# Fixed engine queues from merged streams, paired value products, and another order of VectorE's passes in a three-layer attention kernel

## The diff under test

The list of heads has 4 conv heads fewer ahead of the first ffn head (which is head 30, was 34), the first ffn window is 24 steps long, was 32. Within an ffn head VectorE's order per tile u was a(u), half of the row maxima, c(u-1), b(u), the other half, d(u-1); it is a(u), d(u-1), b(u), all row maxima, c(u). The items of each engine are put in streams, whose own order is fixed, and `merge` puts the streams of all engines together: it steps through a model of the queues with the lengths in `LASTS` and the waits in `needs`, and takes for each engine the stream whose next item can start first, plus 0.05 us for each step of its planned place; VectorE's passes of ffn heads (a to d) are one stream and its row maxima another. The choice of the score buffer comes out of the same model. The value products of steps 2k and 2k+1 stand behind each other, at the later one's place. The parts that name "copy", "halve" and "fold" have no items here: no pass of these names is made. Instruction shapes and counts on every engine stay the same. Leaving out what is renamed only:

```diff
 OW = T // GROUPS
 RING = 4
 STACKS = 6
+MASKS = 16
+COPIES = 2
+COPIED = (0,)
 MASKED = -1.0e30
 REMOVED = -3.0e38
 LAYERS = ("conv", "attn", "ffn")
@@ -40,11 +43,11 @@
 
 
 
-ORDER = ["conv"] * 14 + ["attn"] * 8 + ["conv"] * 12 + ['ffn', 'attn', 'attn', 'conv'] * 6 + ["ffn", "attn", "conv"] * 60
+ORDER = ["conv"] * 14 + ["attn"] * 8 + ["conv"] * 8 + ["ffn", "attn", "attn", "conv"] * 4 + ["ffn", "attn", "conv"] * 60
 LAG = 2
 AHEAD = 10
 FETCH = 5
-FIRST_WINDOW = 32
+FIRST_WINDOW = 24
 
 
 def halves(layer, j):
@@ -138,16 +141,15 @@
     for u in range(TILES + 1):
         if u < TILES:
             out.append((b, "a", u))
-        out += maxima((spots + 1) // 2)
         if u:
-            out.append((b, "c", u - 1))
+            out.append((b, "d", u - 1))
...
@@ -138,16 +141,15 @@
     for u in range(TILES + 1):
         if u < TILES:
             out.append((b, "a", u))
-        out += maxima((spots + 1) // 2)
         if u:
-            out.append((b, "c", u - 1))
+            out.append((b, "d", u - 1))
         if u < TILES:
             out.append((b, "b", u))
-        out += maxima(spots // 2)
-        if u == TILES:
+        out += maxima(spots)
+        if u < TILES:
+            out.append((b, "c", u))
+        if u == TILES - 1:
             out.append((b, "negate", 0))
-        if u:
-            out.append((b, "d", u - 1))
     assert not rows
     return out
 
@@ -197,11 +199,6 @@
...
-def mask_time(b, u):
-
-    at = PASS_AT[b.g, "d", u][1] + 0.2
-    r, nxt = (b.rank, u + 2) if u + 2 < TILES else (b.rank + 1, u + 2 - TILES)
-    if b.rank >= 2:
-        at = max(at, TILES * (F_HEADS[b.rank - 2].g + 1) - 0.3)
-    if r < len(F_HEADS):
-        limit = PASS_AT[F_HEADS[r].g, "b", nxt][0]
-        at = min(at, limit - 0.01)
-        assert at > PASS_AT[b.g, "d", u][0]
-    if b.rank >= 2:
-        assert at >= TILES * (F_HEADS[b.rank - 2].g + 1) - 0.3
-    return min(at, TILES * b.g - 0.2)
+PLANNED = fill_buffers()
 
...
+ITEMS = {
+    "pe": [(s + 0.1 + 0.3 * n, "block", HEAD[s // TILES], s % TILES, n)
+           for s in range(TILES * N) for n in range(len(halves(HEAD[s // TILES].kind, s % TILES)))]
+    + [(fill, "tile", HEAD[g], u, 0) for (g, u), (_, _, fill) in PLANNED.items()]
+    + [((s | 1) + LAG + 0.8 + 0.01 * (s % 2), "values", HEAD[s // TILES], s % TILES, 0) for s in range(TILES * N)]
     + [(turn_step(b.g) + 0.95, "turn", b, 0, 0) for b in HEAD]
-    + [(max_step(b.g) + 0.95, "max_rows", b, 0, 0) for b in HEAD]
-    + STEPS["pe"])
-SCALAR_ORDER = by_slot(
-    [(s + 0.35 + 0.3 * n, "exps", HEAD[s // TILES], s % TILES, n)
-     for s in range(TILES * N) for n in range(len(halves(HEAD[s // TILES].kind, s % TILES)))]
-    + [(mask_time(b, u), "mask", b, u, 0) for b in F_HEADS for u in range(TILES)]
+    + [(max_step(b.g) + 0.95, "max_rows", b, 0, 0) for b in HEAD],
+    "act": [(s + 0.35 + 0.3 * n, "exps", HEAD[s // TILES], s % TILES, n)
+            for s in range(TILES * N) for n in range(len(halves(HEAD[s // TILES].kind, s % TILES)))]
+    + [(PASS_AT[b.g, "d", u][1] + 0.2, "mask", b, u, 0) for b in F_HEADS for u in range(TILES)]
+    + [(begin, name, b, u, 0) for begin, _, b, name, u in PASSES if name == "copy"]
     + [(TILES * (b.g + 1) + LAG - 1 + 0.85, "head_done", b, 0, 0) for b in HEAD]
     + [(turn_step(b.g) + READ, "rows_out", b, 0, 0) for b in HEAD]
-    + [(max_step(b.g) + READ, "maxrow", b, 0, 0) for b in HEAD]
-    + STEPS["act"])
-VECTOR_ORDER = by_slot(
-    [(begin, name, b, u, 0) for begin, _, b, name, u in PASSES if name != "negate"]
-    + STEPS["dve"])
-POOL_ORDER = by_slot(
-    [(turn_step(b.g) + READ + 0.05, "invert", b, 0, 0) for b in HEAD]
+    + [(max_step(b.g) + READ, "maxrow", b, 0, 0) for b in HEAD],
+    "dve": [(begin, name, b, u, 0) for begin, _, b, name, u in PASSES if name not in ("negate", "copy")],
+    "pool": [(turn_step(b.g) + READ + 0.05, "invert", b, 0, 0) for b in HEAD]
     + [(turn_step(b.g) + READ + 0.1, "normalise", b, 0, 0) for b in HEAD]
     + [(begin, name, b, u, 0) for begin, _, b, name, u in PASSES if name == "negate"]
-    + STEPS["pool"])
-SYNC_ORDER = by_slot([(s, "fetch", b, 0, 0) for s in LOADS for b in LOADS[s]] + STEPS["sp"])
+    + [(begin + 0.6, "halve", b, u, 0) for begin, _, b, name, u in PASSES if name == "copy"],
+    "sp": [(s, "fetch", b, 0, 0) for s in LOADS for b in LOADS[s]]
+    + [(16 * (i - 1), "load", i, 0, 0) for i in range(1, IMAGES)],
+}
+LASTS = {
+    "block": 0.22, "tile": 0.44, "values": 0.46, "turn": 0.4, "max_rows": 0.5,
...
+    "exps": 0.57, "mask": 1.06, "copy": 1.06, "head_done": 0.4, "rows_out": 0.3, "maxrow": 1.02,
...
+    "a": 1.22, "b": 1.29, "c": 1.22, "d": 1.29,
...
+}
...
+EAGER = 0.05
+PAIRS = True
...
+def merge():
+
+    streams = {}
+    for engine, items in ITEMS.items():
+        for item in items + STEPS[engine]:
+            at, name, of, u, n = item
+            stream = name
+            if name in "abcd":
+                stream = "passes"
+            elif name in ("max", "fold"):
+                stream = "maxima"
+            elif name in ("invert", "normalise"):
+                stream = "normalise"
+            elif name in ("tile", "negate"):
+                stream = name, of.kind == "ffn"
+            elif isinstance(of, Chain):
+                stream = "epilogue" if name in ("transpose_mix", "mix_out", "project", "residual", "residual_added", "store") else "prologue"
+            streams.setdefault(engine, {}).setdefault(stream, []).append(item)
+    lists = {e: [sorted(v, key=lambda i: (i[2].g, i[3]) if i[1] in ("tile", "fetch", "negate", "max") else (i[0], i[1]))
+                 for v in streams[e].values()] for e in streams}
+    place = {e: [0] * len(lists[e]) for e in lists}
+    free = dict.fromkeys(lists, 0.0)
+    done, order = {}, {e: [] for e in lists}
+    buffers, buffer_of, out = [("start", None), ("start", None)], {}, {}
+    prologue_order = sorted(PROLOGUES.values(), key=lambda c: c.order)
+    emptied = [None]
+    done["start"] = 0.0
+
...
+    def needs(name, of, u, n):
+
...
+        if name == "tile":
+            at = min((done.get(k, 1e9), i) for i, (k, _) in enumerate(buffers))
+            return [key("fetch", of, 0), buffers[at[1]][0]]
+        if name == "block":
+            out = [key("maxrow", of, 0), key("fetch", of, 0)] if not u and not n else []
+            if of.kind == "ffn" and not u and not n:
+                out += [key("mask", of, i) for i in range(TILES)]
+            e = of.exps + exps_before(of.kind, u) + n
+            return out + ([EXPS[e - 2]] if e >= 2 else [])
+        if name == "exps":
+            s = TILES * g + u
+            return [key("block", of, u, n)] + ([key("values", HEAD[(s - RING) // TILES], (s - RING) % TILES)] if s >= RING else [])
+        if name == "values":
+            last = u | 1 if PAIRS else u
+            out = [key("exps", of, last, len(halves(of.kind, last)) - 1)]
+            if not u:
+                out.append(key("v_out", PROLOGUES[of.kind, of.image], 1))
+                out += [key("head_done", HEAD[g - 1], 0)] if g else []
+            return out
...
+        if name == "mask":
+            i = TILES * of.rank + u - MASKS
+            old = F_HEADS[i // TILES] if i >= 0 else None
+            return [key("d", of, u)] + ([key("block", old, 7, 1)] if old else [])
...
+        if name == "b":
+            i = TILES * of.rank + u - 2
+            return [key("a", of, u)] + ([key("mask", F_HEADS[i // TILES], i % TILES)] if i >= 0 else [])
+        if name in ("c", "d"):
+            return [key(chr(ord(name) - 1), of, u)]
...
+    def start(engine, item):
+        at, name, of, u, n = item
+        t = free[engine]
+        if name in EMPTIED_BY and emptied[0] is not None:
+            if emptied[0] not in done:
+                return None
+            t = max(t, done[emptied[0]] + 0.06)
+        for k in needs(name, of, u, n):
+            if k not in done:
+                return None
+            t = max(t, done[k] + 0.06)
+        return t
+
+    left = sum(len(v) for lists_ in lists.values() for v in lists_)
+    choice = {}
+    while left:
+        best = None
+        for e in lists:
+            for i, stream in enumerate(lists[e]):
+                if place[e][i] < len(stream):
+                    item = stream[place[e][i]]
+                    t = start(e, item)
+                    if t is not None:
+                        score = (t + EAGER * item[0], t)
+                        if e not in choice or score < choice[e][0]:
+                            choice[e] = (score, i, item, t)
+        assert choice, [(e, lists[e][i][place[e][i]][1:2]) for e in lists for i in range(len(lists[e])) if place[e][i] < len(lists[e][i])]
+        e = min(choice, key=lambda e: choice[e][3])
+        _, i, item, t = choice[e]
+        choice.clear()
+        at, name, of, u, n = item
+        place[e][i] += 1
+        left -= 1
+        free[e] = t + length(name, of, u, n)
+        k = key(name, of, u, n)
```

(171 more changed lines are left out.)

75 lines of the change are left out of this document (42 added, 33 removed).

## The computation

```
conv: group norm, qkv; softmax(q k^T * 0.25) v;           projection, (x + h) / sqrt(2)
attn: layer norm, qkv; causal softmax(q k^T * 0.25) v;    projection, added to the stream
ffn:  layer norm, a 3-tap convolution over positions, qkv;
      logits = q k^T * 128**-0.5
      _, idx = top_k(logits, 16)                # per row of 1024
      out = softmax over these 16, times v;     projection, added to the stream
```

## Where the time went without the edit

| | us |
|---|---|
| time, median of 3 runs | 3827.96 (3826.96 to 3830.05) |
| profiled execution, time | 3827.13 |
| its span | 3825.3 |
| TensorE busy | 3209.8 (84%) |
| VectorE busy | 3375.8 (88%) |
| ScalarE busy | 2544.8 (67%) |
| GpSimd busy | 903.9 (24%) |

### Its profile

How to read it: one execution, slowest core, us unless ns; L and a number is a source line. 1 busy time by engine, 2 the same in 40 slices (tenths; PEclk the granted TensorE clock), 3 DMA queues, 4 the chain that set the end, 5 groups by cost and what they waited for, 6 DMA issues and landing times. The chain is left out here.

```text
span 3825.3 us, 67730 instructions
## 1 busy us (share of the span) xinstructions
PE 3209.8 (84%) x26260; PEld 1361.3 (36%) x26260; DVE 3375.8 (88%) x4183; ACT 2544.8 (67%) x4385; POOL 903.9 (24%) x1198
## 2 busy tenths in 40 slices
PE   6999988888998889888898889888887877776776
PEld 2334333333443334333343333333343433332332
DVE  4746577887999899989999899998999999999996
ACT  4876867666776767767676766767675756564544
POOL 1242433113131312222132312223121311120101
PEclk9999999898999999999999899999999889786667
DMA  2321121101020101201011100101010100000000
GB/s 84 93 94 33 67 83 67 42 26 50 26 89 26 59 22 40 75 22 58 19 60 63 46 26 22 66 21 54 26 47 31 51 17 27 13 17 34 23 1 6
DMA packets 76302, 165.00 MB, mean 43 GB/s; under 512 B 8912, under 2 KB 9168, under 8 KB 75984
## 3 DMA queue, kind: packets, MB, share of 16 engines
q1 hardware_dynamic: 75264, 159.42, 12.4%
q10 hardware_dynamic: 720, 1.25, 0.1%
HBM read 80.94 MB, written 79.69 MB: 42 GB/s over the span
## 5 line engine op out<-in xcount | busy, mean ns | idle before, releaser
L731 ACT ACTIVATE p_exp<-score_t 128x512 f32<-128x512 f32 (+3 forms) x2816 | 1503.9, 570 | 713.1 <-PE score_t L994 467.5
L879 DVE TENSOR_REDUCE rowmax<-score 128x1 f32<-128x1024 f32 (+7 forms) x1024 | 1001.0, 980 | 323.8 <-PE score L962 216.9
L962 PE MATMUL score<-kstack,qstack 96*128 96x512 bf16 (+3 forms) x2816 | 891.3, 393 | 458.6 <-DVE picked L890 242.4
L988 PE MATMUL score_t<-qstack,kstack 98*128 98x512 bf16 (+3 forms) x2816 | 1061.3, 394 | 65.8 <-ACT p_exp L731 55.2
L1007 PE MATMUL o_acc<-p_exp,v 128*17 128x256 f32 (+4 forms) x12288 | 931.1, 378 | 0.3
L635 POOL TENSOR_TENSOR inv_sum<-rows,neg_one 128x8 f32<-128x8 f32 x192 | 318.1, 1657 | 1619.5 <-ACT rows L754 1619.5
L883 DVE MAX8 best<-score 128x8 f32<-128x1024 f32 x512 | 625.6, 1222 | 31.9 <-PE score L962 31.0
L894 DVE MAX8 next_best<-picked 128x8 f32<-128x1024 f32 x512 | 621.5, 1214 | 0.0
L890 DVE MATCH_REPLACE8 picked<-best,score 128x1024 f32<-128x1024 f32 x512 | 620.7, 1212 | 0.6 <-issue 0.6
L898 DVE MATCH_REPLACE8 picked<-next_best,picked 128x1024 f32<-128x1024 f32 x512 | 618.0, 1207 | 0.0
L736 ACT ACTIVATE unpicked<-picked 128x1024 bf16<-128x1024 f32 x512 | 541.4, 1057 | 77.2 <-DVE picked L898 75.0
(11 more groups left out here) (98 smaller groups left out, 1963.3 us busy)
## 6 DMA issues: line engine op xcount, KB each, us to landing
qstack<-q_rows SPq DMA_DIRECT2D x192, 192.0 KB, 2.7
kstack<-k_rows SPq DMA_DIRECT2D x192, 192.0 KB, 3.3
q_rows<-qparts SPq DMA_DIRECT2D x24, 768.0 KB, 3.5
k_rows<-kparts SPq DMA_DIRECT2D x24, 768.0 KB, 3.3
q_rows<-qparts SPq DMA_DIRECT2D x24, 512.0 KB, 4.5
k_rows<-kparts SPq DMA_DIRECT2D x24, 512.0 KB, 4.2
q_rows<-qparts SPq DMA_DIRECT2D x24, 256.0 KB, 5.0
k_rows<-kparts SPq DMA_DIRECT2D x24, 256.0 KB, 4.8
```

The lines of the kernel that those rows point to most:

```text
L731: nc.scalar.activation(p_exp[:, s % RING, half * HALF + lo:(half + 1) * HALF], score_t[:, u % 2, lo:HALF], ACT.Exp, scale=SCALE[b.kind]).t ...
L879: nc.vector.reduce_max(rowmax[:, b.rank % 4, u:u + 1], flat[BUFFER[b.g, u][0]][:, 0:w], AX_X).then_inc(x_used, 1)
L962: ins = nc.tensor.matmul(dst[:, half, 0:w], q, kstack[0:ROWS, to, half * HALF:half * HALF + w], start=True, stop=not masked)
L988: ins = nc.tensor.matmul(dst[:, lo:HALF], k, qstack[0:ROWS_M, to, half * HALF + lo:(half + 1) * HALF], start=True, stop=not (diagonal or b ...
```

## Forecast, written ahead of the run

The prediction took VectorE to bound the kernel, its work unchanged, and subtracted idle time: 3828 - 20 (earlier ffn passes) - 35 (mask waits) - 60 (score tile waits) = 3713 us, between 3645 and 3785.

## Measured

The edit cost 1.2% of the run time.

The changed kernel took 3873.32 us, median of 4 runs (3873.05 to 3876.84), against 3827.46 us before (3822.75 to 3830.05). The ratio is 1.0123, with a 95% interval of 1.0106 to 1.0141. The profiled execution took 3873.05 us, with a span of 3871.1 us and a mean granted TensorE clock of 0.881 (before 0.912).

The account below looks back on a forecast made before the run.

Parts of the forecast that it names:

- VectorE bounds the kernel, and its work stays: Whole kernel: VectorE's 3375.8 us of busy time do not change; the time is that plus its idle time, about 450 us.
- The ffn passes begin 24 steps sooner: First 500 us: first MAX8 some 44 us sooner, VectorE idle for about half of that stretch; 20 us gained.
- The waits for masks go: ffn heads: masks wanted some five passes after the last removal, not about three; 35 of VectorE's 38.1 us wait go.
- The queues follow what should be ready: 500 to 3500 us: buffer free before the row maxima, passes and maxima separate streams; 60 of about 154 us wait go.
- The way to the other side: 1000 to 3500 us: score tiles late, VectorE's idle share up 4.5 points, 112 us, about 3865 us; chance of slower 0.11.
- Short attn maxima behind each other: Row maxima, 500 to 3500 us: little time to fill a score tile, so the rest of the 154 us wait stays.
- Paired products: TensorE's value products in pairs: take away slack, as exponentials need a buffer whose product comes a step later; counted as nothing.

## Looking back

### Why the prediction was wrong

The main cause of the slower time: the merged queues were planned with wrong lengths, and with the maxima in pairs the error lands on the one place that has no slack. The model took 1.22 us for a MAX8 and 1.29 us for a removal, where VectorE needs 1.13 and 1.20, and took what TensorE writes as ready 0.16 us too soon. VectorE therefore runs ahead of the plan, four passes of each of 512 tiles by 0.36 us. TensorE takes its queue in order, and still has value products and transposed score blocks ahead of the score tile when its buffer comes free: in one such place of the trace TensorE began the tile 2.2 us after the buffer was free, behind two of each, where VectorE wanted it whole after about 1.1. With the measured lengths (of VectorE's passes and maxima, and of TensorE's handoff) and nothing else changed the kernel took 3718.9 us instead of 3873.3.

The forecast was 3713 us, with a range from 3645 to 3785, from 3828 less three terms (20, 35 and 60 us).

- *VectorE bounds the kernel, and its work stays.* Right in the main. It was busy 3375.8 us before and 3385.8 after; of the 46 us that the profiled span grew, 36 were idle time of VectorE.
- *The ffn passes begin 24 steps sooner, 44 us, worth 20 us.* The first MAX8 came 73 us sooner (440.5 against 513.5), and in the first 1000 us VectorE did 76 us more work. But most of that work is not the list's: the merge alone, with the old list of heads, already brought the first MAX8 to 495.8 us and 59 us more work. The new list and first window, put into the merged kernel with single products, brought some 21 us more (757.0 to 778.5), so the term itself was about right. What the step left out is that a merged queue starts the passes as soon as its model has their tiles ready.
- *The waits for masks go, 35 us.* Right as a wait: 38.1 us fell to 10.1 between 500 and 3500 us. With the new pass order alone they were gone between 1000 and 3000 us, yet that kernel took 3823.1 us, as before: what the masks gave, the waits for score tiles took (64.7 to 115.7 us in that stretch).
- *The queues follow what should be ready, and 60 of the 154 us of waits for score tiles go.* This is the step that failed. They rose by about 99 us, from 152.6 (61.4, 60.2 and 31.0) to 251.8 (138.0, 83.1 and 30.7). I read "what should be ready" as what is ready; it is what a model with fixed lengths says is ready. The model's 1.22 us is the mean length of a record of MAX8 before, and the trace of the kernel before already shows that maxima in unbroken work follow each other faster:

```profile
504.46 5.79 DVE L879 TENSOR_REDUCE rowmax<-score 128x1 f32<-128x1024 f32 x5 [1.25 <-PE score L962]
```

Five of them take 5.79 us, and so start 1.14 us apart with records of 1.22. Even with measured lengths the term would have been too large: those waits then fell to 116.9 us, by 36 and not 60.
- *The way to the other side: queues fixed by modelled lengths, score tiles late behind products; 4.5 points of idle share, 112 us, about 3865 us.* This is what happened between 1000 and 3500 us, and nearly at its price: VectorE's idle time there rose from 111.7 to 229.4 us, by 118 us or 4.7 points. The 76 us gained in the first 1000 us gave most of it back, and the 46 us of the measured difference are about what is left. That 3865 lies near the measured 3873 is in part luck: it does not follow from the prediction's terms (3828 less 20 and 35, plus 112, is 3885), and the early gain was put at 20 us.
- *Short attn maxima behind each other leave little time to fill.* The wait was there, but not for the short ones: the fourth attn and the fourth conv tile waited 51.3 and 55.3 us in that stretch, the second attn tile 2.1 us. What counts is that the buffer comes free only one of VectorE's operations before it is wanted: 175.4 of the 177.6 us for which maxima waited from 1000 to 3000 us lie at such places.
- *Paired products count for nothing.* They count for 38 us: the changed kernel with single products took 3911.4 us. And only about half of them were paired, since the merge left 799 of 1536 alone. Behind a single product TensorE starts its next matmul 0.56 us after the product's start (1507.00 to 1507.56), behind two in a row 0.99 us (1505.02 to 1506.01), so two in a row spare 0.13 us. The Trainium skill, "TensorEngine Tiling (Array Packing)", Key Properties, says that changing the tiling mode drains TensorE; the products use 32-column groups of the array and the score blocks all of it, and the 0.13 us agree with that, though no run here takes the mode change away by itself.

That it takes two parts to do the harm is shown. With the old list of heads and single products, the merge alone took 3829.6 us, the new pass order alone, in the old queues, 3823.1, and the two together 3898.2. With the new list and paired products, going back to the old pass order in the merged queue took the time from 3873.3 to 3798.7. In that old order, from 1000 to 3000 us, 504 maxima had two of VectorE's operations between the buffer's release and its use, and 47 only one; in the new order 235 have only one. With two, there are up to 2.3 us to fill it, and most late tiles are forgiven: the 504 waited 37.2 us in all, the 235 waited 175.4.

The lower clock by itself does not account for the slower time. The mean granted clock fell from 0.912 to 0.881, but the kernel with the merge alone had 0.881 too and took 3829.6 us, and that with measured lengths had 0.892 and took 3718.9. TensorE's records show the two levels, 2.4 and 1.2 GHz: a matmul of 512 columns has a record of 0.38 us at the one and of 0.61 at the other. A wait of 1.70 us ahead of a fourth conv maximum, at 1509.74 us of the changed kernel, passed at the upper level. One of 2.53 us ahead of a fourth attn maximum, at 1538.09 us, began at the lower: from 1525 to 1550 us TensorE was busy for 18.95 of 25 us and its granted clock was 0.79 on average. How much of the attn waits is the clock's was not separated.

TensorE began the late tile only after the products and blocks ahead of it, which agrees with the Trainium skill, "TensorE: Matmul & The Clock Gate", Step-by-step: what each phase is for: matmuls stay in program order, and only weight loads are pulled ahead. The same section has the end of a matmul drain while the next streams, which agrees with a next item that starts 0.44 us after a score tile's start and a VectorE that begins to read it after 0.64.

What stays open: which of the corrected lengths matters, VectorE's or the 0.16 us of TensorE, was not tried apart. Each run is one packing of the queues, and small edits give another; the new list of heads and first window, with the new pass order and single products, cost some 13 us (3898.2 to 3911.4 us), which could be the packing and is not explained. Why the fourth conv maximum still waits 22.8 us with measured lengths was not followed up, nor was it why the model, with measured lengths, plans an end at 3519 us for a kernel that took 3718.9.

### What to carry to other kernels

A queue that a model merges is only as good as its lengths, and these must be the spacing from start to start in unbroken work, not the length of a record: here 1.13 against 1.22 us, worth 154 us together with corrected maxima and handoff. Before forecasting such a change, set each length of the model beside the trace. Count, for each use of a buffer, the operations of the consumer between its release and its next use: here the waits lay where there was only one (about 1.1 us). With two buffers, put a pass that needs no buffer between two that do.

### What the runs showed of the hardware

- Records of VectorE's passes overlap: MAX8, MATCH_REPLACE8 and a 1024-wide reduction each have a record of 1.21 to 1.22 us and start 1.13 us after each other. Summed records are 8% more than the time they take.
- Value products of one step have a record of 0.63 us on TensorE, and the next matmul starts 0.56 us after they do; for those of two steps behind each other it is 1.06 and 0.99 us.
